# A residual chain of four conditional matmuls: Q on 64 columns, some loads later, the first pairs' work in another order

### What does this kernel compute?

```python
x = x + (einsum('bct,bcd->bdt', x, weights0[subjects]) + bias[subjects][:, :, None])
h = einsum('bsi,ji->bsj', x, Wt)
z = einsum('bsj,brj->bsr', h, A[idx1]);  l = einsum('bsr,bor->bso', z, B_w[idx1])
x = x + einsum('bsi,oi->bso', x, W_base) + einsum('bso,po->bsp', l, Wp) * scaling[idx1]
x = x + einsum('bct,bcd->bdt', x, weights2[conditions])
x = x + einsum('btd,od->bto', x, W) + einsum('btr,bor->bto', einsum('btd,brd->btr', x, A3[idx3]), Bm[idx3]) * scalings[idx3]
```

### What does the change do?

The Q products run on 64 columns and VectorE doubles the result. The loads of W0 and of the adapter indices are issued by ScalarE's queue behind a wait for the second half of Wp; Bm is loaded behind A and Wt; x of pairs 1 to 3 is fetched behind the first w2 tiles; the gather of the w2 rows waits for A, where it waited for W3. The four first gathers of R stand in a row. VectorE, ScalarE and TensorE get parts of the one-time work and of pair 1's z split at other places in their lists.

```diff
@@ -237,9 +237,9 @@
             sp.dma_start(a3t_sb, a3t).then_inc(loaded["a3t"], 16)
             sp.dma_start(wbase_sb[:], wbase).then_inc(loaded["wbase"], 16)
             sp.dma_start(n3_sb[:], w3t).then_inc(loaded["w3t"], 16)
-            sp.dma_start(q3_sb, bmt).then_inc(loaded["bmt"], 16)
             sp.dma_start(a1t_sb, a1t).then_inc(loaded["a1t"], 16)
             sp.dma_start(wt_sb, wt).then_inc(loaded["wt"], 16)
+            sp.dma_start(q3_sb, bmt).then_inc(loaded["bmt"], 16)
 
             def fetch_x(t, j):
                 sp.dma_start(x_f[j][:, :, :].rearrange("p k n -> p (k n)"),
@@ -262,8 +262,7 @@
                 sp.dma_start(r_table[RANKS * hl:RANKS * hl + E1 * RK, :], qn_part.bitcast(f32)).then_inc(table_stored, 16)
                 sp.dma_start(r_table[RANKS * hl + E1 * RK:RANKS * hl + RANKS, :], q3_part.bitcast(f32)).then_inc(table_stored, 16)
 
-            for j in range(GP):
-                fetch_x(j, j)
+            fetch_x(0, 0)
             store_r_table(0, r_hi_ready, qn_hi, q3_hi)
             store_r_table(1, r_lo_ready, qn_lo, q3_lo)
             sp.wait_ge(w2_plus_i, 1)
@@ -271,6 +270,8 @@
             sp.wait_ge(w2_first_stored, 16)
             for h in range(2):
                 fetch_w2(h, h)
+            for j in range(1, GP):
+                fetch_x(j, j)
             for t in range(GP, GP + 2):
                 sp.wait_ge(x_ready, t - GP + 1)
                 fetch_x(t, t - GP)
@@ -329,10 +330,8 @@
                 pe.wait_ge(wpt_loaded[half], 16)
                 for m in range(KT):
                     for k in range(KT // 2 * half, KT // 2 * (half + 1)):
-                        last = nc.tensor.matmul(
-                            bank[m][:, 0:128], wpt_sb[:, k, cols(m)],
-                            bwt_sb[:, k, :].rearrange("p (o n) -> p o n", o=1).to_broadcast([128, 2, E1 * RK]),
-                            start=(k == 0), stop=(k == KT - 1))
+                        last = nc.tensor.matmul(bank[m][:, 0:E1 * RK], wpt_sb[:, k, cols(m)], bwt_sb[:, k, :],
+                                                start=(k == 0), stop=(k == KT - 1))
                     if half:
                         last.then_inc(q_done, 1)
 
@@ -426,6 +425,7 @@
                     pe.wait_ge(n13_ready, k + 1)
                     for part in range(2):
                         nc.tensor.matmul(bank[7][:, :], ones_r[:, :], n13[:, k, part, :], start=(k == 0 and part == 0), stop=False)
+                picked_coupling()
                 nc.tensor.matmul(bank[7][:, :], pick_e[0:64, :], qn_sb[0:64, :], start=False, stop=False)
                 pe.wait_ge(pick_a_ready, 1)
                 nc.tensor.matmul(bank[7][:, :], pick_a[:, :], q3_sb, start=False, stop=True).then_inc(sum_done, 1)
@@ -447,7 +447,6 @@
                             nc.tensor.matmul(g_ps[even][:, :], x_hl[j][:, k, xp, :], n13[:, k, np_, :],
                                              start=(k == 0 and xp == 0 and np_ == 0), stop=False)
                     if isinstance(h, int) and t == 0:
-                        picked_coupling()
                         channel_products(0, 0, 1)
                     need(pe, r_loaded[parity * GP + j], 16 * group_use(h, parity))
                     need(pe, z_ready, t + 1)
@@ -475,9 +474,6 @@
         @block.scalar
         def _(act):
             act.dma_start(subj_i[:, :], subjects).then_inc(loaded["subjects"], 16)
-            for copy in range(2):
-                act.dma_start(w0_f[64 * copy:64 * copy + 64, :, :], w0t).then_inc(loaded["w0"], 16)
-            act.dma_start(adapters_sb[:, :, :], adapters.to_broadcast([128, 2, B])).then_inc(loaded["adapters"], 16)
 
             def load_subjects(h, j):
                 return nc.values_load_multi_w_load_instructions(
@@ -535,6 +531,10 @@
 
             act.wait_ge(ones_ready, 1)
             nc.scalar.copy(ones_r[:, :], ones[:, :]).then_inc(ones_r_ready, 1)
+            act.wait_ge(wpt_loaded[1], 16)
+            act.dma_start(adapters_sb[:, :, :], adapters.to_broadcast([128, 2, B])).then_inc(loaded["adapters"], 16)
+            for copy in range(2):
+                act.dma_start(w0_f[64 * copy:64 * copy + 64, :, :], w0t).then_inc(loaded["w0"], 16)
             act.wait_ge(loaded["subjects"], 16)
             first_subjects = [load_subjects(0, j) for j in range(GP)]
             second_subjects = [load_subjects(1, j) for j in range(GP)]
@@ -597,22 +597,25 @@
                     even = j % 2
                     if not isinstance(h, int) or t >= 1:
                         g_high(t - 1, 1 - even)
-                    z_high(t, even)
+                    if not isinstance(h, int) or t != 1:
+                        z_high(t, even)
                     if j < GP - 1 or before_end(h, 1):
                         z_swap(t + 1, 1 - even)
                     if j < 1 or before_end(h, 1):
                         x_high(t + 3, (j + 3) % GP, h + 1 if j < 1 else h + 2)
+                    if isinstance(h, int) and t == 0:
+                        w2_high(1, 1)
                     if j < 2 or before_end(h, 1):
                         gather_u(load_combos(t + 2), t + 2, even)
+                    if isinstance(h, int) and t == 0:
+                        z_high(1, 1)
+                        l_high(0, 0)
+                        act.wait_ge(sum_done, 1)
+                        nc.scalar.copy(sum_f, bank[7][:, :]).then_inc(sum_ready, 1)
                     if before_end(h, 2):
                         if j == 0:
                             need(act, l_done, 2 * (h + 1))
                         pair_w0(load_subjects(h + 2, j), parity, j)
-                    if isinstance(h, int) and t == 0:
-                        w2_high(1, 1)
-                        l_high(0, 0)
-                        act.wait_ge(sum_done, 1)
-                        nc.scalar.copy(sum_f, bank[7][:, :]).then_inc(sum_ready, 1)
                     if j == 2 and before_end(h, 1):
                         l_high(h + 1, 1 - parity)
                     if j == 3 and before_end(h, 2):
@@ -655,7 +658,7 @@
                 dve.wait_ge(q_done, m + 1)
                 nc.vector.tensor_tensor(
                     q_sb[:, m, :, :].rearrange("p c (e r) -> p c e r", e=E1),
-                    bank[m][:, 0:128].rearrange("p (c e r) -> p c e r", e=E1, r=RK),
+                    bank[m][:, 0:E1 * RK].rearrange("p (o e r) -> p o e r", o=1, e=E1).to_broadcast([128, 2, E1, RK]),
                     scale1_sb[:, :].rearrange("p (o e i) -> p o e i", o=1, i=1).to_broadcast([128, 2, E1, RK]), ALU.mult
                 ).then_inc(q_ready, 1)
 
@@ -671,6 +674,10 @@
             dve.wait_ge(loaded["adapters"], 16)
             nc.vector.scalar_tensor_tensor(combo_sb[:, :], adapters_sb[0:1, 1, :], float(E1), adapters_sb[0:1, 0, :],
                                            ALU.mult, ALU.add).then_inc(combo_ready, 1)
+            dve.wait_ge(loaded["w3t"], 16)
+            for k in range(KT):
+                diag = slice(128 * k, 128 * k + 128)
+                nc.vector.tensor_tensor(n3_sb[:, k, diag], n3_sb[:, k, diag], ident[:, :], ALU.add).then_inc(n3_ready, 1)
             a_by_pair = adapters_sb[:, 1, :].rearrange("p (q b) -> p q b", b=2)
             e_by_pair = adapters_sb[:, 0, :].rearrange("p (q b) -> p q b", b=2)
             for hl in range(2):
@@ -678,10 +685,6 @@
                     rows = slice(64 * hl + RB * b, 64 * hl + RB * b + RB)
                     nc.vector.tensor_scalar(r_of_a[rows, :], a_by_pair[rows, :, b], r_row[rows, 1:2], r_row[rows, 0:1],
                                             ALU.mult, ALU.add).then_inc(r_row_ready, 1)
-            dve.wait_ge(loaded["w3t"], 16)
-            for k in range(KT):
-                diag = slice(128 * k, 128 * k + 128)
-                nc.vector.tensor_tensor(n3_sb[:, k, diag], n3_sb[:, k, diag], ident[:, :], ALU.add).then_inc(n3_ready, 1)
             dve.wait_ge(r_row_ready, 11)
             for hl in range(2):
                 for b in range(2):
@@ -693,14 +696,14 @@
             dve.wait_ge(pg_done, 1)
             nc.vector.tensor_tensor(pg_f[:, :, E1 * RK:], bank[4][:, :].rearrange("p (m r) -> p m r", m=KT), a3t_sb, ALU.add
                                     ).then_inc(pg_f_ready, 1)
-            dve.wait_ge(loaded["bmt"], 16)
-            nc.vector.tensor_scalar(q3_sb, q3_sb, scale3_sb, None, ALU.mult).then_inc(q3_ready, 1)
             for k in range(KT):
                 diag = slice(128 * k, 128 * k + 128)
                 last = nc.vector.tensor_tensor(wbase_sb[:, k, diag], wbase_sb[:, k, diag], ident[:, :], ALU.add)
             last.then_inc(n1_ready, 1)
             dve.wait_ge(qn_done, 1)
             nc.vector.tensor_copy(qn_sb, bank[7][:, :]).then_inc(qn_ready, 1)
+            dve.wait_ge(loaded["bmt"], 16)
+            nc.vector.tensor_scalar(q3_sb, q3_sb, scale3_sb, None, ALU.mult).then_inc(q3_ready, 1)
             dve.wait_ge(loaded["w0"], 32)
             for copy in range(2):
```

(42 more changed lines are left out.)

### What does the profiler show before the change?

The page is one execution under the profiler, slowest core; times in us unless marked ns, Lnnn a source line. Parts: engine busy times, 40 slices in busy tenths (PEclk is TensorE's granted clock), DMA queues, the critical chain, the costliest instruction groups (busy, mean ns, idle before and its releaser), DMA issues.

```text
span 344.3 us, 7616 instructions
## 1 busy us (share of the span) xinstructions
PE 335.5 (97%) x1587; PEld 269.8 (78%) x1587; DVE 253.5 (74%) x501; ACT 229.7 (67%) x636; POOL 188.0 (55%) x284
## 2 busy tenths in 40 slices
PE   7899998999999999999999999999999999999995
PEld 7845556878888888888888888888888888888884
DVE  2689989977777777777777777676777777777644
ACT  1149746767777777777686867676767777766640
POOL 1207898746656565655555556565455645565420
PEclk9999999999999999999999999999999999999999
DMA  7996692999889878888998797979898889886532
GB/s 190 413 406 165 147 323 79 245 312 296 240 255 240 251 241 253 254 242 229 248 250 255 232 263 233 255 238 251 241 241 268 224 252 243 240 246 200 182 124 93
DMA packets 53523, 82.30 MB, mean 239 GB/s; under 512 B 22513, under 2 KB 23026, under 8 KB 52866
## 3 DMA queue, kind: packets, MB, share of 16 engines
q1 hardware_dynamic: 47904, 62.81, 62.2%
q0 software_dynamic: 5296, 18.91, 17.9%
q10 hardware_dynamic: 306, 0.39, 0.5%
HBM read 62.16 MB, written 19.92 MB: 238 GB/s over the span
## 4 chain that ended last, share of the span: by engine, by line
PE 81%; DVE 7%; DMA 7%; issue 1%; SPq 1%; ACT 1%; ACTq 1%; POOL 0%; DVEq 0%; POOLq 0%
PE bank L447 50%; PE bank L398 12%; PE bank L317 8%; PE bank L455 4%; PE bank L454 4%; DMA n_sb<-w3t 3%; DMA w_rows<-w,small_sb 3%; PE bank L380 2%; DVE u_table L627 2%; DVE x_hl L627 1%; DVE n L627 1%; DVE w_b L627 1%; DVE s_sb L732 1%; DVE l_hl L627 0%; DVE l_sb L756 0%
## 5 line engine op out<-in xcount | busy, mean ns | idle before, releaser
L447 PE MATMUL bank<-n,x_hl 128*128 128x512 f32 x768 | 189.6, 396 | 0.0
L447 PEld LDWEIGHTS bank<-n,x_hl 128*128 128x128 f32 x768 | 140.2, 189 | 28.5
L949 POOL TENSOR_TENSOR zs<-zw 128x128 f32<-128x128 f32 x64 | 45.0, 703 | 106.9 <-DVE zw L773 106.8
L783 DVE SCALAR_TENSOR_TENSOR out_sb<-s_sb,beta_cols,bank 128x512 f32<-128x512 f32 x63 | 46.9, 747 | 59.4 <-issue 41.6
L926 POOL DMA_INDIRECT r_sb<-r_table,r_at x64 | 66.9, 1046 | 9.8 <-issue 2.6
L398 PE MATMUL bank<-g_hl,l_hl 128*128 128x512 f32 x189 | 53.7, 393 | 0.0
L627 DVE TENSOR_TENSOR x_hl<-x_f,x_hl 128x512 fp32r<-128x512 f32 x64 | 51.1, 798 | 2.0 <-ACT x_hl L516 0.8
L499 ACT CAST w_b<-w_table 128x64 fp32r x128 | 24.4, 243 | 41.5 <-issue 41.5
L529 ACT CAST g_hl<-bank 128x512 fp32r<-128x512 f32 x64 | 37.2, 582 | 17.3 <-PE bank L455 17.0
L493 ACT CAST u_sb<-u_table 128x256 fp32r x128 | 45.4, 403 | 2.0 <-issue 1.7
L627 DVE TENSOR_TENSOR g_hl<-bank,g_hl 128x512 fp32r<-128x512 f32 (+1 forms) x65 | 43.8, 676 | 2.4 <-ACT g_hl L529 2.3
(11 more groups left out here) (119 smaller groups left out, 299.2 us busy)
## 6 DMA issues: line engine op xcount, KB each, us to landing
x_f<-xt SPq DMA_DIRECT2D x64, 256.0 KB, 3.7
s_sb<-sum_batch SPq DMA_DIRECT2D x128, 128.0 KB, 3.8
out<-out_sb SPq DMA_DIRECT2D x63, 256.0 KB, 4.5
w_f<-w_batch SPq DMA_DIRECT2D x32, 128.0 KB
w_batch<-w_rows SPq DMA_DIRECT2D x1, 1792.0 KB, 8.5
u_table<-wpt SPq DMA_DIRECT2D x2, 512.0 KB, 6.1
wbase_sb<-wbase SPq DMA_DIRECT2D x1, 1024.0 KB, 9.1
n_sb<-w3t SPq DMA_DIRECT2D x1, 1024.0 KB, 11.5
```

Source lines behind the costliest of these rows:

```text
L447: nc.tensor.matmul(g_ps[even][:, :], x_hl[j][:, k, xp, :], n13[:, k, np_, :], start=(k == 0 and xp == 0 and np_ == 0), stop=False)
L783: nc.vector.scalar_tensor_tensor(out_sb[slot], s_sb[slot][:, :], beta_cols[:, bass.ds(t, 1)], out_ps[even][:, :], ALU.mult, ALU.add).then_ ...
L949: nc.gpsimd.tensor_tensor(zs[even][:, :], zw[even][:, 0:128], zw[even][:, 128:256], ALU.add).then_inc(zs_ready, 1)
```

### What were the times without the change?

| | before |
|---|---|
| device time, median of 3 | 345.75 us (345.63 to 345.78) |
| the profiled execution's own time | 346.24 us |
| its span | 344.3 us |
| TensorE busy (PE) | 335.5 us, 97% |
| VectorE busy (DVE) | 253.5 us, 74% |
| ScalarE busy (ACT) | 229.7 us, 67% |
| GpSimd busy (POOL) | 188.0 us, 55% |
| TensorE busy between 80 and 200 us | 120.00 us |
| adapter indices, from issue to landing | 7.3 us |

### Faster or slower?

The edit cost 0.52% of the run time.

The change made the kernel slower: 347.66 us against 345.78 us before, medians of 19 executions each in one comparison. The ratio is 1.0052, with a 95% interval of 1.0037 to 1.0067. One of the 19 executions after, at 351.83 us, was in a slower state of the chip and is left out of the ratio. The forecast was 344.1 us, range 342.9 to 345.5.

The account below looks back on a forecast made before the run. TensorE was taken to bound the kernel, busy 335.5 of 344.3 us. Gains of 0.5 and 1.5 us less a 0.4 us charge made 1.6 us, so 345.75 would become about 344.1 us, range 342.9 to 345.5.

Parts of the forecast that it names:

- The change can only win what TensorE idles in the opening.: Whole kernel: TensorE, busy 335.5 of 344.3 us and without idle from 80 to 200 us, passes opening wins to the end.
- Its only charge, 0.4 us: Column sums of n13: pick_a now follows the 1.50 us w2 subtraction, so TensorE newly waits for it, estimated 0.4 us.
- 0.5 us in the opening: Before the Qn product: 0.3 us wait for W_base gone, 0.2 us because additions no longer queue behind four adapter operations.
- 1.5 us from z_lo (the low part of z) and the evacuation of L: After the opening's Q products: two TensorE waits for z_lo, together 1.2 us, and 0.3 us for evacuating L, all won.
- the 1.6 of the sum: Whole kernel: net gain forecast, 0.5 + 1.5 - 0.4 = 1.6 us.
- The strongest way to slower: Opening: indices land about 16.3 us, delaying Qn 0.7 us; full pick_a wait, 1.5 us not won; 346.6 us; slower's chance 0.08.

### Why was the prediction wrong?

The main cause of the measured 1.9 us is two parts of the change that meet in one stretch of the DMA queues, from 32 to 41 us: x of pairs 1 to 3, fetched behind the first w2 tiles instead of at the start, and the four first gathers of R, issued in a row instead of between GpSimd's multiplications. With both put into the kernel before, and nothing else, it took 347.72 us, and the whole change 347.66. With x alone fetched early again the changed kernel took 344.44 us, and with the gathers alone spread again 344.62. Either one taken away gives back 3 us and leaves the kernel 1.4 to 1.5 us faster than before. So the changed kernel can afford one of the two and not both. The changed kernel with neither part was not run, so the price of one part alone is not known there. In the kernel before, the late x alone gave 346.61 us against 345.98, which is not clear of noise.

The path: x of pair 1 landed 6.33 us after its issue (3.56 with the gathers spread), at 41.1 us. ScalarE, which is in order, stood in front of its cast, with the gather of U for pair 0 behind it. With that gather ahead of the cast and nothing else moved, the first z product started at 39.69 us instead of 42.49. TensorE had nothing from 39.58 to 42.49 us, and the granted clock then stood at 0.50 for about 3.4 us. With ten filler matmuls in the gap the clock held 1.00 in the profiled execution and the products up to the first g took 2.56 us instead of 4.21: the clock cost 1.65 us on top of the wait of 2.9 us.

The lower clock is also what sets the pair apart from one part alone. In 17 of the 19 executions of the changed kernel the mean granted clock was 0.995 or less, which is what half the clock for 3.4 of 345 us gives; the other two, at 0.999 and 1.000, took 346.51 and 346.16 us, where the median of the 17 is 347.73. With x early or with the gathers spread none of nine executions each had such a mean.

Against the points of the prediction:

- "The change can only win what TensorE idles in the opening." The steady part did not move (TensorE busy for 120.00 of the 120.00 us between 80 and 200 us in every kernel). But the sentence looked at one side only: a new idle in the opening passes on to the end in the same way.
- The step that failed is one that the sum left out. It had no term for the later fetch of x, nor for the gathers in a row, and gave no reason for putting them at nothing; they cost the wait of 2.91 us and the 1.65 us of slower products. Its only charge, 0.4 us, was for a wait for pick_a (an operand of the column sums of n13), and no such wait appeared. The trace of before had the numbers for a first estimate: the loads of the first w2 tiles are issued until 34.88 us (32.14 + 2.74), a load of x took 3.7 us to land in the median, so x of pair 1, issued behind them, would be there at about 38.6 us, and ScalarE had cast it at 37.36 us and gone on to the gather of U at 38.22 us. Such an x is what the kernel with the gathers spread had: it landed at 38.68 us and TensorE waited 1.0 us. So this estimate would have shown a wait of about 1 us. The rest of the 2.91 us came with the gathers in a row, under which the load took 6.33 us and not the median 3.7, and the lower clock on top of that.
- 0.5 us in the opening, from an earlier W_base and fewer operations ahead of the additions to W3: of the right sign and about the right size. The Qn product started 2.05 us earlier (14.46 us instead of 16.51), and then TensorE waited 1.71 us for Wt, a wait that the prediction did not see behind the others. 0.35 us was left at the end of the last products ahead of the first z product. In the four other kernels with this opening (x early, gather of U first, gap filled, gathers spread) TensorE was ready 0.4 to 0.9 us earlier than before.
- 1.5 us from z_lo (the low part of z) and the evacuation of L: the waits went, as said, and more came: from the first g product to the z product of pair 3 TensorE took 12.57 us (46.70 to 59.27) where it had taken 15.61 (42.62 to 58.23), 3.0 us less. In the changed kernel the late start alone can account for 2.1 us of this, since the kernel before with only the two bad parts took 13.49 us (46.40 to 59.89), also without a wait for z_lo. But the new order has its own effect: with x early and with the gathers spread, the first g product started on time (42.61 and 42.64 us) and the stretch took 12.62 and 12.73 us. So the term was worth 2.9 to 3.0 us there, twice what was counted, and 1.2 to 1.5 us of it went again between the z products of pairs 3 and 5 (10.38 and 10.63 us, 9.16 before). That these two kernels end 1.4 to 1.5 us faster, near the 1.6 of the sum, is in part luck. The changed kernel was 4.08 us late at the first g product, 1.04 us at the z product of pair 3, 1.73 us at that of pair 5 and 1.18 us at that of pair 7, and 1.2 us at the end of the profiled span.
- The strongest way to slower, late adapter indices ahead of the additions to W3: it happened in small, and cost nothing. The indices were issued at 6.96 us and took 6.9 us; W3 had landed at about 13.6 us, VectorE stood 1.27 us for the indices until 13.92 us, and the additions started at 14.13. But TensorE was at its own products until 14.47 us. In the kernel with the gather of U first, the indices landed at 15.18 us and TensorE waited 0.62 us for the additions. The 346.6 us given for this way was below the measured time too.

What stays open: the whole change gains nothing over its two bad parts alone (347.66 and 347.72 us), though the rest of it is worth 2.0 us when the gathers are spread (344.62 against 346.61). By the traces the whole change is 0.62 us ahead at the z product of pair 3 (59.27 against 59.89 us), and both kernels start the g product of pair 4 at the same time, 69.59 and 69.53 us. So the lead is lost between these two products. In four of the other kernels (x early, gathers spread, gap filled, gather of U first) TensorE waited 0.62 to 0.86 us for beta, whose first sums are GpSimd's, so a lead won earlier is at least in part lost there (the whole change waited 0.19 us, its two bad parts alone not at all); that this is the whole reason was not tested. Nor is it known why x of pair 1 took 5.50 us to land in the kernel before with x late alone and 3.56 in the changed one with the gathers spread.

### What carries over to other kernels?

When a change moves a load later, put a term in the sum for it, from the next reader's start and the queue's other traffic in that stretch, and ask what stands behind that reader on its in-order engine: here the victim was a gather that needed no part of the late load. Two moves that each fit into the slack can use the same slack; test them crossed, with the case that has neither, since undoing either one alone looks like the whole cure. And price a new gap of the matmul engine with the clock of the work after it, read from the granted clock in the windows.

### What did the runs show of the hardware?

TensorE's clock. In the changed kernel TensorE was idle for 2.91 us ahead of the first z product, and the granted clock went from 1.00 to 0.50 (2.4 to 1.2 GHz) at about 42.8 us, 0.3 us after TensorE restarted; it came back at about 46.2 us. In the kernel before with both bad parts, idle from 39.74 to 42.38 us, the clock fell at about 42.05 us, still within the idle and 2.3 us into it, and came back at about 45.45 us. In both it stood at 0.50 for 3.4 us, though TensorE was at work again. In the profiled executions it stayed at 1.00 after an idle of 1.82 us, and when filler matmuls took 2.39 us of the gap.

Whether it falls differs between executions of one kernel. In the executions whose clock is on record, a mean granted clock of 0.995 or less was seen so often:

| kernel | wait ahead of the first z product | executions with that mean |
|---|---|---|
| before | none | 1 of 41 |
| changed, gather of U first | 0.17 us | 0 of 10 |
| changed, x early | 0.64 us | 0 of 9 |
| changed, R gathers spread | 1.01 us | 0 of 9 |
| changed, gap filled | 1.14 us | 2 of 8 |
| before, x late | 1.82 us | 2 of 10 |
| before, x late and R gathers in a row | 2.63 us | 4 of 5 |
| changed | 2.91 us | 17 of 19 |

The waits are those of the one profiled execution. For the executions without a profile only the mean is known, not where the clock fell.

Queues. With GpSimd's R gathers in a row, the w2 tiles and x, which go through another queue, land later: the cast of the first w2 tile started at 37.1 to 37.9 us in the five kernels with them in a row, and at 36.0 to 36.4 us in the three with them spread. Where x was fetched late, its load for pair 1 took 5.9 to 6.3 us with the gathers in a row and 3.56 and 5.50 us with them spread. The Trainium skill, page "DMA: Bandwidth & Descriptors", section "Queues, rings and completion order", says that each DMA engine takes turns between the queues it has work for, packet by packet. By that rule the loads of x and of the w2 tiles share each engine's time with the gathers. The traces agree in direction, with 6.33 us instead of 3.56 us for one load of x in the changed kernel and 6.23 instead of 5.50 in the kernel before.

GpSimd beside VectorE. The four subtractions that make the low half of the table U took 5.81 us before, while GpSimd multiplied, and 2.49 us after, while it issued gathers:

```profile
32.29 5.81 DVE L627 TENSOR_TENSOR u_table<-s_sb,u_table 128x512 fp32r<-128x512 f32 x4
```

and after:

```profile
31.47 2.49 DVE L630 TENSOR_TENSOR u_table<-s_sb,u_table 128x512 fp32r<-128x512 f32 x4
```

It is 5.80 to 5.82 us in both further kernels with the gathers spread and 2.48 to 2.54 us in the four further ones with them in a row. The Trainium skill, page "GPSIMD Engine Reference", section "1. Specifications", says that GpSimd's SBUF interfaces are shared with VectorE and contend with its instructions that have two SBUF inputs; these subtractions have two, and the traces agree. The 3.3 us that VectorE won in this way bought nothing: it then waited 3.98 us for ScalarE's cast of the w2 tile.
